# The first coupling of a recurrent kernel from unscaled fp32 couplings, its low couplings on GpSimd

### What is the reference?

```python
def _derivative(q, p, drive, coupling, bias):
    i_couple = jnp.tanh(q) @ coupling.T          # (rows, 512) @ (512, 512)
    dq = q - q ** 3 / 3.0 - p + drive + i_couple + bias
    dp = EPSILON * (q + ALPHA - BETA * p)
    return (dq, dp)
# _rk4_step: four derivatives, then q and p clipped; q0 = p0 = cond_2048
x = x + _L0_cond_ref(cond_2048, cond_2048, x, L0_cond_coupling, L0_cond_bias)
x = x + _L1_cond_ref(x, cond_2048[:, None, :], ...)   # scale and shift from cond, qkv, 16 heads, softmax, W_out
```

### What was edited?

cond_T is loaded ahead of ScalarE's two coupling chunks, and the first tanh is taken from it without a scale. The first coupling is 16 fp32 products of the unscaled couplings with that tanh, chunk by chunk as the couplings land; VectorE multiplies the sum in PSUM by the scale. ScalarE scales the factors that GpSimd scaled before. coup_hi is made by ScalarE (chunks 0, 1) and VectorE (2, and 3 behind the first gather). coup_lo is made by GpSimd in two operations a chunk, in slots 0, 1, 2 and 5. The split of p moves to stage 1 in step 0. The tables of line_up, which add a wait for a semaphore that is already up at some stages, are changed.

```diff
-        DVE_LINE_UP = [(17, 20), (48, 51), (77, 81), (92, 92), (107, 112), (129, 132), (140, 142), (150, 152), (173, 173), (191, 193), (198, 203), (216, 223), (233, 233), (254, 254)]
-        ACT_LINE_UP = [(1, 3), (34, 35), (48, 51), (62, 92), (70, 72), (82, 84), (115, 116), (135, 148), (145, 148), (167, 180), (177, 180), (199, 212), (209, 212), (231, 244), (234, 244), (247, 253)]
+        DVE_LINE_UP = [(1, 1), (1, 1), (10, 11), (18, 20), (31, 31), (39, 41), (51, 51), (58, 61), (71, 71), (89, 92), (112, 112), (140, 143), (156, 163), (173, 173), (179, 183), (191, 193), (198, 203), (216, 223), (233, 233), (239, 243), (251, 253)]
+        ACT_LINE_UP = [(34, 35), (64, 72), (64, 92), (82, 84), (115, 116), (135, 148), (145, 148), (167, 180), (177, 180), (199, 212), (209, 212), (231, 244), (234, 244), (247, 253)]
...
+        COUP_LO_AT = [0, 1, 2, 5]
...
@@ TensorE
-                if n == 0:
-                    pe.wait_ge(tanh_first_ready, 1)
-                    pe.wait_ge(coup_hi_ready, C)
-                    products(coup_hi, tanh_first, range(C), range(C), anew=True)
-                    pe.wait_ge(ident_16_ready, 1)
-                    sum_issued(tanh_first, anew=True)
-                    for k in range(C):
-                        pe.wait_ge(coup_lo_ready, k + 1)
-                        products(coup_lo, tanh_first, [k], range(C))
...
+                if t == 1:
+                    pe.wait_ge(coup_lo_ready, k + 1)
...
+            def couple_first(k):
+                pe.wait_ge(coup_in[k], 16)
+                for chunk in range(C):
+                    mm = pe.matmul(ps_chunk(chunk), coup_f32[:, k, chunk * P:(chunk + 1) * P], tanh_step[0][:, k * B:(k + 1) * B],
+                                   start=(k == 0 and chunk % 2 == 0), stop=(k == C - 1), skip_group_check=True)
+                if k == C - 1:
+                    mm.then_inc(coupled, 2)
+            pe.wait_ge(tanh_f32_ready, 2)
+            for k in range(C - 1):
+                couple_first(k)
             pe.wait_ge(ones_ready, 1)
             pe.wait_ge(max_ready1, C + 1)
             pe.matmul(psum[:, 7, 0:1], ones[:, :], coup_max[:, C:C + 1], start=True, stop=True).then_inc(max_spread, 1)
+            couple_first(C - 1)
             pe.wait_ge(ident_ready, 1)
-            for n in range(INST):
+            pe.matmul(ps_issued, ident[:, :], tanh_step[0][:, :], start=True, stop=True, skip_group_check=True).then_inc(issued_summed, 1)
+            pe.wait_ge(ident_16_ready, 1)
+            pe.wait_ge(coup_hi_ready, C)
+            background(0)
+            for n in range(1, INST):
                 couple(n)
                 background(n)
...
@@ ScalarE
+            act.dma_start(cond_sb[:, :, :], cond_T).then_inc(cond_in, 16)
             for c in range(1, C, 2):
                 act.dma_start(coup_f32[:, c, :], coup_T[:, c, :]).then_inc(coup_in[c], 16)
-            act.dma_start(cond_sb[:, :, :], cond_T).then_inc(cond_in, 16)
             act.dma_start(bias_col[:, :], bias_c).then_inc(cols_in, 16)
...
+            act.wait_ge(cond_in, 16)
+            act.activation(tanh_of(0)[:, :], cond_flat, ACT.Tanh).then_inc(tanh_f32_ready, 2)
+            act.activation(q1_sq[:, :], cond_flat, ACT.Square, scale=FACTORS[STAGES] / STEP_IN[0]).then_inc(sq_ready, 1)
+            act.wait_ge(factors_ready, len(FACTORS))
+            act.wait_ge(scale_ready, 1)
+            find_hi(0)
...
+            find_hi(1)
+            act.wait_ge(scalars_ready, 2)
...
-                if s == 0:
+                if s == 0 and t or n == 1:
                     split_p(t, 1)
                     split_p(t, 2)
                     split_p(t, 3)
                     keep_p(t)
...
@@ VectorE
-                dve.tensor_scalar(q_first[:, :], flat, scale[:, 0:1], 1.0 / STEP_IN[0], ALU.mult, ALU.mult).then_inc(input_ready, 2)
                 dve.wait_ge(cols_in, 16)
+                dve.wait_ge(scale_ready, 1)
                 dve.tensor_scalar(bias_s[:, :], bias_col[:, :], -P_SHIFT, scale[:, 0:1], ALU.add, ALU.mult).then_inc(bias_ready, 1)
                 dve.tensor_scalar(p_state[:, :], flat, -P_SHIFT, scale[:, 0:1], ALU.add, ALU.mult).then_inc(p_ready, 1)
-                for c in range(C // 2, C):
-                    dve.tensor_scalar(coup_hi[:, c, :], coup_f32[:, c, :], scale[:, 0:1], None, ALU.mult).then_inc(coup_hi_ready, 1)
                 dve.tensor_scalar(q1[:, :], flat, scale[:, 0:1], 1.0 / STEP_IN[0], ALU.mult, ALU.mult).then_inc(q1_ready, 1)
-            def split_coupling():
-                for c in range(C):
-                    if c == 0:
-                        dve.wait_ge(coup_hi_ready, C)
-                    stt(coup_lo[:, c, :], coup_f32[:, c, :], scale[:, 0:1], coup_hi[:, c, :], ALU.mult, ALU.subtract).then_inc(coup_lo_ready, 1)
+                dve.wait_ge(coupled, 2)
+                for h in range(2):
+                    dve.tensor_scalar(ps_couple[h], ps_couple[h], scale[:, 0:1], None, ALU.mult).then_inc(input_ready, 1)
+                find_hi(C - 2)
...
@@ GpSimd
+            def find_lo(c):
+                if c == 0:
+                    pool.wait_ge(coup_hi_ready, C)
+                    pool.wait_ge(coupled, 2)
+                pool.tensor_scalar(coup_f32[:, c, :], coup_f32[:, c, :], scale[:, 0:1], None, ALU.mult).then_inc(coup_scaled, 1)
+                pool.wait_ge(coup_scaled, c + 1)
+                pool.tensor_tensor(coup_lo[:, c, :], coup_f32[:, c, :], coup_hi[:, c, :], ALU.subtract).then_inc(coup_lo_ready, 1)
...
+                if n in COUP_LO_AT:
+                    find_lo(COUP_LO_AT.index(n))
                 background(n)
                 if s == 3 and t + 1 < T:
                     clip_p(t)
```

More of the change, by code:

```diff
@@ L187, in fhn_attention_program @@
         cond_sb = sb("cond_sb", [P, C, B])
-        q_first = sb("q_first", [P, CB])
         stage_out = [sb(f"stage_out{s}", [P, CB]) for s in range(STAGES)]
@@ L191, in fhn_attention_program @@
         tanh_f32 = [sb(f"tanh_f32{k}", [P, CB]) for k in range(2)]
-        tanh_first = sb("tanh_first", [P, C, B], F16)
         tanh_moved = [sb(f"tanh_moved{k}", [P, C, B], F16) for k in range(2)]
@@ L266, in fhn_attention_program @@
             sem(n) for n in ("max_ready1", "max_spread", "scale_step", "scale_ready", "scalars_ready", "factors_ready"))
+        coup_scaled = sem("coup_scaled")
         coup_hi_ready, coup_lo_ready, bias_ready = sem("coup_hi_ready"), sem("coup_lo_ready"), sem("bias_ready")
@@ L272, in fhn_attention_program @@
         gqk_ready, gqk_step = sem("gqk_ready"), sem("gqk_step")
-        input_ready, tanh_f32_ready, tanh_first_ready, delta_ready, coupled = (
-            sem(n) for n in ("input_ready", "tanh_f32_ready", "tanh_first_ready", "delta_ready", "coupled"))
+        input_ready, tanh_f32_ready, delta_ready, coupled = (
+            sem(n) for n in ("input_ready", "tanh_f32_ready", "delta_ready", "coupled"))
         issued_summed, moved_ready, moved_used, ident_16_ready = (
@@ L340, in stage_in @@
         def stage_in(n):
-            return q_first if n == 0 else stage_out[(n - 1) % STAGES]
+            return stage_out[(n - 1) % STAGES]
         LAST = TILES - 1
@@ L608, in couple, with products @@
                 first, second = range(2), range(2, C)
-                def products(w, x, ks, chunks, after=None, anew=False):
+                def products(w, x, ks, chunks, after=None):
                     for k in ks:
@@ L613, in products @@
                             mm = pe.matmul(ps_chunk(chunk), w[:, k, chunk * P:(chunk + 1) * P], x[:, k, :],
-                                           start=(anew and k == 0 and chunk % 2 == 0), stop=(k == C - 1), skip_group_check=True)
+                                           start=False, stop=(k == C - 1), skip_group_check=True)
                             if after and k == ks[0] and chunk == chunks[0]:
@@ L617, in products, with sum_issued @@
                     return mm
-                def sum_issued(x, anew=False):
-                    return pe.matmul(ps_issued, ident_16[:, :], x[:, :, :].rearrange("p c b -> p (c b)"), start=anew, stop=True, skip_group_check=True)
+                def sum_issued(x):
+                    return pe.matmul(ps_issued, ident_16[:, :], x[:, :, :].rearrange("p c b -> p (c b)"), start=False, stop=True, skip_group_check=True)
                 def fill(pieces):
@@ L650, in couple @@
                     fill(2)
-                products(coup_hi, tanh_delta, first, first, after=(delta_ready, 2 * n + 1))
+                products(coup_hi, tanh_delta, first, first, after=(delta_ready, 2 * n - 1))
                 products(coup_hi, tanh_delta, first, second[:1])
-                products(coup_hi, tanh_delta, second, first, after=(delta_ready, 2 * n + 2)).then_inc(coupled, 1)
+                products(coup_hi, tanh_delta, second, first, after=(delta_ready, 2 * n)).then_inc(coupled, 1)
                 products(coup_hi, tanh_delta, first, second[1:])
@@ L923, in _, with load_factors, find_hi @@
```

(74 more changed lines are left out.)

### Where does the old version spend its time?

The page is one execution under the profiler, slowest core; times in us unless marked ns, Lnnn a source line. Parts: engine busy times, 40 slices in busy tenths (PEclk is TensorE's granted clock), DMA queues, the critical chain, the costliest instruction groups (busy, mean ns, idle before and its releaser), DMA issues.

```text
span 450.7 us, 23577 instructions; the slowest of 8 cores (447.7 to 450.7 us)
## 1 busy us (share of the span) xinstructions
PE 422.0 (94%) x7310; PEld 317.2 (70%) x7310; DVE 402.0 (89%) x2623; ACT 315.5 (70%) x1699; POOL 290.3 (64%) x620
## 2 busy tenths in 40 slices
PE   0399999999999999999999999999999999899995
PEld 0399777767777777777767776777676767678873
DVE  2899799999999999999999999999999995778860
ACT  1457576677878787978687778777886774866751
POOL 2438587448788778877777777777778674032443
PEclk9999999999999999999999999999999999999998
DMA  7990000010002000200110020002000201565431
GB/s 150 335 345 19 4 4 2 4 27 4 4 4 73 3 5 5 71 4 4 33 46 3 5 64 12 4 4 74 4 4 4 75 3 24 157 197 162 150 114 70
DMA packets 10500, 25.67 MB, mean 57 GB/s; under 512 B 1800, under 2 KB 1800, under 8 KB 9992
## 3 DMA queue, kind: packets, MB, share of 16 engines
q1 hardware_dynamic: 9800, 23.60, 17.1%
q10 hardware_dynamic: 576, 0.56, 0.5%
HBM read 15.64 MB, written 8.39 MB: 53 GB/s over the span
## 4 chain that ended last, share of the span: by engine, by line
PE 82%; DMA 4%; DVE 4%; POOL 2%; issue 2%; SPq 2%; ACT 1%; POOLq 0%; ACTq 0%; DVEq 0%
PE psum L613 29%; PE psum L625 18%; PE psum L601 17%; PE psum L745 5%; PE psum L527 3%; DMA cond_sb<-cond_T 3%; PE psum L620 2%; PE psum L722 2%; PE psum L564 1%; SPq L472 1%; PE psum L711 1%; PE psum L703 1%; DMA v_scratch<-v_row 1%; POOL head_rms L1466 1%; PE psum L648 1%
## 5 line engine op out<-in xcount | busy, mean ns | idle before, releaser
L613 PEld LDWEIGHTS psum<-tanh_delta,coup_hi 128*128 128x128 f16 x4096 | 121.1, 96 | 35.1 <-DVE tanh_delta L1208 12.8
L613 PE MATMUL psum<-tanh_delta,coup_hi 128*128 128x16 f16 x4096 | 143.7, 170 | 1.0 <-DVE tanh_delta L1208 0.7
L625 PE MATMUL psum<-coup_hi,ident 128*128 128x256 f16 x628 | 125.4, 270 | 0.6 <-DVE stage_out L1158 0.6
L915 ACT ACTIVATE tanh_f<-stage_out 128x32 f32<-128x32 f32 x384 | 67.1, 221 | 64.2 <-DVE stage_out L1158 62.7
L1456 POOL TENSOR_TENSOR pd_part<-p_part,drive 128x64 f32<-128x64 f32 x192 | 60.1, 326 | 43.5 <-ACT p_part L901 43.3
L1158 DVE TENSOR_TENSOR stage_out<-psum,known 128x32 f32<-128x32 f32 x512 | 74.6, 186 | 5.3 <-PE psum L613 3.0
L1182 DVE SCALAR_TENSOR_TENSOR psum<-stage_out,psum 128x64 f32<-128x64 f32 x320 | 70.5, 220 | 0.0
L625 PEld LDWEIGHTS psum<-coup_hi,ident 128*128 128x128 f16 x628 | 43.7, 96 | 33.5 <-issue 31.1
L613 PEld LDWEIGHTS psum<-tanh_moved,coup_lo 128*128 128x128 f16 x1000 | 46.9, 99 | 23.3 <-issue 16.7
L613 PE MATMUL psum<-tanh_moved,coup_lo 128*128 128x16 f16 x1000 | 61.6, 170 | 0.4 <-DVE stage_out L1158 0.3
L1208 DVE TENSOR_TENSOR tanh_delta<-tanh_f,psum 128x32 f16<-128x32 f32 x384 | 59.0, 187 | 0.7
(11 more groups left out here) (162 smaller groups left out, 894.9 us busy)
## 6 DMA issues: line engine op xcount, KB each, us to landing
v_scratch<-v_row SPq DMA_DIRECT2D x14, 256.0 KB
wqkv_f<-w_qkv SPq DMA_DIRECT2D x1, 3072.0 KB, 23.7
x_all<-v_scratch SPq DMA_DIRECT2D x6, 512.0 KB
x_all<-x_T SPq DMA_DIRECT2D x4, 512.0 KB, 24.9
wemb_f<-w_emb SPq DMA_DIRECT2D x1, 2048.0 KB, 15.3
x_scratch<-x_row SPq DMA_DIRECT2D x8, 256.0 KB
x_in<-x_scratch SPq DMA_DIRECT2D x8, 256.0 KB, 3.4
out<-wemb_f SPq DMA_DIRECT2D x8, 256.0 KB, 3.2
```

The costliest lines, as they stand in the source:

```text
L613: mm = pe.matmul(ps_chunk(chunk), w[:, k, chunk * P:(chunk + 1) * P], x[:, k, :], start=(anew and k == 0 and chunk % 2 == 0), stop=(k == C ...
L625: pe.matmul(ps_fill[:, 0:FILL_PIECE], ident_16[:, :], coup_hi[:, 0, 0:FILL_PIECE], start=False, stop=True, skip_group_check=True)
L915: act.activation(tanh_of(n)[:, half], stage_in(n)[:, half], ACT.Tanh, scale=to_q[s]).then_inc(tanh_f32_ready, 1)
```

### What were the times without the change?

| what | value |
|---|---|
| time, median of 3 runs | 452.0 us (451.68 to 452.64) |
| profiled execution's own time | 452.24 us |
| its span, slowest core | 450.7 us (all cores 447.7 to 450.7) |
| PE, DVE, ACT, POOL busy | 422.0, 402.0, 315.5, 290.3 us |
| chain that ended last | PE 82%, DMA 4%, DVE 4%, POOL 2% |

### Did it help?

The edit cost 1.4% of the run time.

The changed kernel took 459.6 us (median of 4 runs, 457.66 to 460.17), the kernel before, run beside it, 452.11 us. The ratio is 1.0136, 95% interval 1.0107 to 1.0166; the quotient of the two medians, 1.0166, lies at its upper end. Runs over 1.5% slower than the fastest of their kernel, in which cores of one die showed a lower granted clock, are left out of all medians and ratios here. The profiled execution took 457.66 us.

The account below looks back on a forecast made before the run. From about 20 us on TensorE's chain was taken to set the pace, its first products held by wemb_f. 452.0 less a gain of 1.0 us gave 451.0 us, if GpSimd keeps up; range 449.4 to 453.3.

Parts of the forecast that it names:

- GpSimd keeps up: Condition on the 451.0 us: GpSimd's three low chunks end in time for its clip of p, which began at 22.85 us.
- The step that failed: GpSimd's three low chunks before the clip of p: 6.3 to 8.7 us, ending 22.3 to 26.2 us, counted as no loss.
- The sum: Whole kernel: 452.0 - 1.0 = 451.0 us, if GpSimd keeps up.
- The start of the chunks: GpSimd's low chunks ahead of its clip of p, estimated to start at 16 to 17.5 us.
- A bound: Each GpSimd low-chunk operation of 512 columns: at most twice a 256-column subtraction of 0.729 us.
- The other side: GpSimd's low chunks hold the clip and stage 4 until about 25 us: 453.5 us; slower by over 0.2%, chance 0.27.
- The early start: Before stage 0: the first gather comes at an estimated 15.5 us, some 3.9 us earlier than 19.41 us.
- The bias column: VectorE, before the first gather: transfer issued at 2.46 us, 11.2 us to landing, so a wait until about 13.7 us.
- The bound by wemb_f: TensorE's first background products wait for this load until 19.7 us; they began at 20.69 before, so gain about 1.0 us.
- The line-up waits: Changed waits at some stages, with no row that prices them: counted as zero.

### Why was the prediction wrong?

It said 451.0 us, about 1 us faster, on one condition: that GpSimd keeps up. It does not, and that is the cause of the result.

- **The main cause.** GpSimd makes three chunks of the low couplings in front of its clip of p, which stage 4 needs. A chunk is two operations of 512 columns, 1.56 and 1.15 us, 2.84 us from start to start. On the slowest core the clip's input was begun at 22.01 us and the clip at 28.61 us, VectorE waited 5.78 us, and the gathers of stages 0 to 4 took 12.30 us where they had taken 5.41. Without these operations (low couplings left at zero) the ratio to the kernel before fell from 1.0136 to 0.9988; with them added to the kernel before and nothing else changed, it rose to 1.0082.
- **The step that failed.** The sum counted GpSimd's wait as nothing, on the condition that GpSimd keeps up, and only the early end of its own estimate bore that out. The prediction priced a chunk at 2.1 to 2.9 us, which held the measured 2.84 us, and put the end of three chunks between 22.3 and 26.2 us. The clip had begun at 22.85 us with 0.5 us of slack, so some three quarters of that range already meant a loss. The runs showed a wait of 5.78 us there on the slowest core, and 6.89 us more from gather 0 to 4. The price that the prediction gave the wait, 453.5 us, even lay outside its own range, which ended at 453.3.
- **The start of the chunks** was the term that was mis-sized. It was put at 16 to 17.5 us; the cores started them at 17.08 to 20.07 us and clipped at 25.62 to 28.61 us. They start 1.94 us behind the first gather, on the earliest core as on the slowest, and on the slowest that gather was late. A bound was too low as well: twice a subtraction of 256 columns (0.729 us) gives 1.46 us, and the multiplication took 1.56.
- **The other side.** The rival named was this very wait, at 453.5 us with the clip until about 25 us. Its mechanism was right and its size too small, by the same late start and long chunk.
- **The early start** came out near its number, but by luck, as the reason was another. The first gather was estimated at 15.5 us and came at 15.14 to 16.15 us on six cores, 17.78 and 18.13 us on two, against 17.9 to 19.41 us before. The bias column, the reason given, did not hold it: it had landed before the scale on every core, and bias_s began 0.3 us behind the scale. On the two latest cores the last coupling chunk held the scale; VectorE waited 3.56 and 4.00 us for it. On four others TensorE did in part, a cost that the prediction had at nothing: its new products of the unscaled couplings stand ahead of the product that spreads the maximum, which began 0.66 to 1.35 us behind the last maximum's end, where the other four cores show 0.41 or 0.42 us.
- **The bound by wemb_f**, the load that the first background products wait for, was put at 19.7 us, and with it the gain at 1.0 us. The products did begin at 19.70 us on the slowest core, but by chance: wemb_f had landed 0.13 us earlier and TensorE came from work of its own. Over the cores they began between 16.54 and 20.62 us, on four of them after a wait for the load of 0.47 to 1.26 us. With the low couplings left at zero the bound is real: seven of the eight cores waited for wemb_f, 0.29 to 1.99 us, and the time was even with that of before (0.9988, 0.9959 to 1.0017). So also without GpSimd's wait no gain of 1 us is shown. One more part of that is seen: stage 1 takes 2.21 us in place of 1.37, since the split of p now stands in it. After the last gather seven of the eight cores need 82.2 to 83.0 us after, and all eight 81.6 to 82.1 before; that part was not tried.
- **The line-up waits** counted as zero, rightly for the changed kernel: from gather 32 to 240 it takes 280.51 to 281.08 us over the cores, before 280.78 to 281.26.

The Trainium skill, "GPSIMD Engine Reference", Engine selection, gives elementwise work to VectorE and calls GpSimd about twice as slow with two inputs and near line rate with one. The advice agrees with the trace: VectorE made four low chunks in 2.91 us before, 0.73 us each, GpSimd needs 2.84 us for one, in two operations. The remark on one input does not, and the measurement decides: the multiplication by a scale, one input of 512 columns, took 1563 ns, more than the 1153 ns of the subtraction with two.

### What carries over to other kernels?

Work handed to an engine that looks idle delays everything that stands behind it in that engine's program: find the next operation there that the critical chain needs, and compare when the new work ends with when that operation must begin, not with the engine's busy share (65% here). When a range of such ends lies mostly past the deadline, the loss is the likely case. After any edit that adds or drops an instruction on an engine, compare the steady stretch far behind it before reading the total.

### What did the runs show that was not expected?

One instruction less at the head of ScalarE's program made twelve single stages from stage 36 on 0.24 to 0.30 us longer, the same ones in both kernels that lacked it, some 3.1 us in all between gathers 32 and 240; one idle wait in its place took that away (284.06, then 281.08 us). Such waits are what the line_up tables place, and the slow stages lie along ScalarE's table: in eight of the twelve the tanh stands right behind the last wait of one of its ranges (as stage 213 behind 209 to 212), in the other four right behind the second (as stage 137 behind 135 and 136). So a table belongs to one exact program. The Trainium skill, "Runtime: NRT & Kernel Launch", Instruction fetch mechanics, says that programs are fetched in blocks and that crossing into the next is mostly hidden. The runs show a cost that hangs on an instruction's place in the program; whether fetching is behind it was not tried.

The last coupling chunk does not land alike on the eight cores. With the conditioning ahead of it on ScalarE's queue, the last maximum began between 9.32 and 13.04 us and the first gather between 15.14 and 18.13 us. With the last chunk on SyncE's queue, and ScalarE's program at its old length, all cores made their first gather between 15.38 and 16.29 us; the whole time did not show a clear gain (1.0136, then 1.01 with 1.0065 to 1.0135).
